# Another owner and order for the first rows of the second attention: sums, roots, casts and the split of row 0's maxima

**Profiler page.** How to read it: one execution, slowest core, us unless ns; L and a number is a source line. 1 busy time by engine, 2 the same in 40 slices (tenths; PEclk the granted TensorE clock), 3 DMA queues, 4 the chain that set the end, 5 groups by cost and what they waited for, 6 DMA issues and landing times.

```text
span 696.0 us, 14054 instructions
## 1 busy us (share of the span) xinstructions
PE 556.7 (80%) x4162; PEld 386.6 (56%) x4162; DVE 466.3 (67%) x1380; ACT 405.0 (58%) x1092; POOL 344.5 (49%) x462
## 2 busy tenths in 40 slices
PE   5995989999999999674477866049888889869886
PEld 4885777777787777454344533035454455425554
DVE  1246477777777787654234554178999999859995
ACT  1246676876666666313323422027888888858886
POOL 3411136666566666656234655476565563234441
PEclk9998899999999999786767997558999999989999
DMA  9869992212000100088899775633222200000001
GB/s 331 305 197 221 279 323 75 80 53 73 31 26 18 45 13 12 10 236 231 248 275 286 138 109 77 136 121 98 63 81 84 84 23 13 0 1 24 30 30 38
DMA packets 57712, 78.56 MB, mean 113 GB/s; under 512 B 10851, under 2 KB 45181, under 8 KB 57536
## 3 DMA queue, kind: packets, MB, share of 16 engines
q1 hardware_dynamic: 42304, 63.18, 29.9%
q0 software_dynamic: 10752, 9.51, 7.7%
q10 hardware_dynamic: 4608, 5.26, 2.8%
HBM read 49.27 MB, written 44.38 MB: 135 GB/s over the span
## 4 chain that ended last, share of the span: by engine, by line
issue 14%; DMA 14%; DVE 13%; POOL 5%; PE 4%; ACT 2%; DVEq 1%; SPq 0%; POOLq 0%; ACTq 0%
DMA summed<-OS,SI 13%; DVE nm L1156 3%; POOL rstd L1648 1%; POOL X L1739 1%; POOL sent L1664 1%; DVE RD L1164 1%; PE PS L751 1%; PE PS L733 1%; PE PS L848 1%; ACT P L1546 1%; DVE M L1237 1%; DVE st L1313 1%; DVE OA L1165 1%; DMA NV<-summed 1%; DVE WOW L1174 1%
## 5 line engine op out<-in xcount | busy, mean ns | idle before, releaser
L1664 POOL DMA_INDIRECT sent<-XR,where x128 | 134.8, 1053 | 45.5 <-issue 39.6
L1408 ACT ACTIVATE P<-PS,nmx 128x128 f32<-128x128 f32 x256 | 91.2, 382 | 21.3 <-DVE nmx L961 21.3
L1546 ACT ACTIVATE P<-PS 128x512 f32<-128x512 f32 x128 | 72.7, 598 | 12.5 <-PE PS L751 10.8
L1713 POOL DMA_INDIRECT summed<-OS,SI x32 | 50.0, 1562 | 57.9 <-issue 24.3
L1156 DVE TENSOR_REDUCE nm<-PS 128x8 f32<-128x1024 f32 x64 | 77.7, 1215 | 1.1 <-PE PS L733 0.7
L511 PE MATMUL PS<-xnT,NV 128*128 128x128 f32 x512 | 61.3, 279 | 0.8 <-ACT xnT L1395 0.8
L562 PE MATMUL PS<-NV,MID 128*128 128x256 f32 x256 | 61.7, 386 | 0.0
L511 PEld LDWEIGHTS PS<-xnT,NV 128*128 128x128 f32 x512 | 60.1, 195 | 2.8 <-issue 1.0
L1408 ACT ACTIVATION_READ_ACCUMULATOR P<-PS,nmx 128x1 f32 x256 | 56.3, 220 | 0.0
L751 PE MATMUL PS<-WOW 120*128 120x512 bf16 x128 | 47.2, 392 | 5.4 <-ACT P L1546 2.8
L1648 POOL TENSOR_TENSOR rstd<-veps,negroot 128x1 f32<-128x1 f32 x48 | 27.8, 578 | 47.1 <-DVE veps L936 41.4
(11 more groups left out here) (238 smaller groups left out, 1251.4 us busy)
## 6 DMA issues: line engine op xcount, KB each, us to landing
NV<-summed SPq DMA_DIRECT2D x32, 256.0 KB, 3.0
sent<-XG SPq DMA_DIRECT2D x1, 5136.0 KB, 31.7
XG<-sent ACTq DMA_DIRECT2D x32, 160.5 KB, 3.4
summed<-YS SPq DMA_DIRECT2D x1, 4224.0 KB, 29.7
WOW<-wgu SPq DMA_DIRECT2D x9, 384.0 KB, 5.0
turned<-KKA SPq DMA_DIRECT2D x16, 192.0 KB, 3.4
WOW<-turned SPq DMA_DIRECT2D x16, 192.0 KB, 2.4
WOW<-fold SPq DMA_DIRECT2D x3, 992.0 KB, 14.3
```

The lines of the kernel that those rows point to most:

```text
L1408: ins = nc.scalar.activation(P[:, u, h, :], bank[h // 4][:, (h % 4) * 128:(h % 4) * 128 + 128], ACT.Exp, bias=nmx[:, u, h:h + 1], accum_ou ...
L1546: nc.scalar.activation(PE1[:, kv, :], bank[4 + kv % 2], ACT.Exp, scale=SCALE1).then_inc(e_ready, 1)
L1664: nc.gpsimd.indirect_dma_start(sent, bass.IndirectOffsetOnAxis(ap=where[:, r, k:k + 1], axis=0), XR[:, r, :], None, bounds_check=E * CAP - ...
L1713: nc.gpsimd.indirect_dma_start(summed[j % 2], bass.IndirectOffsetOnAxis(ap=SI[:, j:j + 1], axis=0), OS[:, j % RING, :], None, bounds_check ...
```

**Starting point.**

| | before |
|---|---|
| time, median of 3 (range) | 696.54 us (695.25 to 698.05) |
| profiled execution, time | 697.8 us |
| profiled execution, span | 696.0 us |
| busy: PE / DVE / ACT / POOL | 556.7 / 466.3 / 405.0 / 344.5 us |
| mean granted TensorE clock | 0.914 |
| first addition of row 0's sums on GpSimd | 450.22 us from the start of the span |
| last DVE cast of row 2's queries | ends at 471.11 us |

**Reference program.**

```python
x = x + _L0_xattn_ref(_layernorm(x, axis=-1), ctx_512, ...)
x = x + _L0_ffn_ref(_layernorm(x, axis=-1), ...)            # y[tok] += g, the experts' outputs summed by token
x = x + _L1_xattn_ref(_layernorm(x, axis=-1), ctx_512, ctx_512)
x = x + _L1_ffn_ref(_layernorm(x, axis=-1), ...)

def _L1_xattn_ref(q, k, v):      # H, KV = 32, 8; D = E // H = 8; G = 4
    scores = jnp.einsum('bkgsd,bktd->bkgst', qh, kh) / sqrt(D)
    weights = jax.nn.softmax(scores, axis=-1)
    out = jnp.einsum('bkgst,bktd->bkgsd', weights, vh)
```

**Change tried.** Rows 0 and 1 of the sums go from GpSimd to VectorE, each right before the `attend1` that needs it. GpSimd begins with the root of row 0; it sums row 2 after the casts of row 1, and row 3 after the casts of row 2, where before each of these sums came one root and one set of casts earlier. At b == -1 VectorE splits row 0's maxima without steps of row 2 between, takes the first maxima of row 1, and only then the statistics of row 2 and `spread`; row 2's query steps follow these.

```diff
@@ VectorE
+            def total(b, u):
+                dve.wait_ge(yl_in[u], 32)
+                hold(dve)
+                link(nc.vector.tensor_tensor(YL[:, u, 0:2, :], YL[:, u, 0:2, :], YL[:, u, 2:4, :], ALU.add))
+                nc.vector.tensor_tensor(X[:, b, :], YL[:, u, 0, :], YL[:, u, 1, :], ALU.add).then_inc(x2_ready, 1)
+
             def attend1(b, u):
...
+                filling = isinstance(b, int) and b == -1
...
-                if query:
+                if query and not filling:
                     dve.wait_ge(x2_ready, b + 4)
                     hold(dve)
                     var = mark(nc.vector.bn_stats(st[:, v, :], X[:, b + 3, :]))
                 if rows:
                     maxima1(b + 1, v, 2)
-                if query:
+                if query and not filling:
                     reach(var)
...
+                if filling:
+                    dve.wait_ge(a_read, b * 4 + 8)
+                    link(nc.vector.tensor_copy(m(0), n))
+                    link(nc.vector.tensor_tensor(n, n, m(0), ALU.subtract))
+                    link(nc.vector.tensor_copy(m(1), n))
+                    nc.vector.tensor_tensor(m(2), n, m(1), ALU.subtract).then_inc(m3_ready, 1)
+                    maxima1(b + 2, u, 0)
+                    dve.wait_ge(x2_ready, b + 4)
+                    hold(dve)
+                    link(nc.vector.bn_stats(st[:, v, :], X[:, b + 3, :]))
+                    hold(dve)
+                    link(nc.vector.bn_aggr(mv[:, v, :], st[:, v, :]))
+                    nc.vector.tensor_scalar(veps[:, v, :], mv[:, v, 1:2], EPS, None, ALU.add).then_inc(var_ready, 1)
+                    spread(b + 1, v)
+                    rows = ahead = False
...
             for b in range(-3, 2):
+                if b < -1:
+                    total(b + 3, (b + 3) % 2)
                 attend1(b, b % 2)
@@ GpSimd
             values1(0, 0)
-            total(0, 0)
             for b in range(3):
-                total(b + 1, (b + 1) % 2)
+                if b > 1:
+                    total(b, b % 2)
                 root(b + B, b % 2)
                 queries1(b, b % 2)
+            total(3, 1)
             total(4, 0)
             for b in range(2):
                 attend1(b, b % 2)
```

**Forecast.** No engine is full: the second attention's pipeline fills, its path alternating between VectorE and GpSimd. A delay of about 1 us, against uncertain transfer time and about 3 us of lead, gave about +0.5 us: 697.0 us, range 694.0 to 699.2.

**Outcome.** The kernel now needs 0.58% more time.

| | before | after |
|---|---|---|
| time, median of 18 runs each (range) | 695.68 us (692.84 to 698.45) | 700.20 us (696.46 to 703.89) |
| ratio after to before, 95% interval | | 1.0058 (1.0040 to 1.0075) |
| profiled execution, span | 696.0 us | 698.3 us |
| first addition of the sums | 450.22 us | 449.10 us |
| from that addition to the end of the span | 245.8 us | 249.2 us |

The changed kernel is slower by about 0.6%, 2.8 to 5.2 us by the interval. The stages ahead of the second attention are not touched, and end at times that differ by some us from one execution to another (the first addition lies between 443.92 and 451.01 us in the six traces of this study). By that count the two spans differ by 3.4 us.

The account below looks back on a forecast made before the run.

Parts of the forecast that it names:

- The likeliest class: Whole kernel: a time within 0.5% of the kernel before, chance 0.89; faster by over 0.5% had 0.06, slower 0.05.
- The early lead: Start of second attention: row 0's root 2.2 us earlier, row 1's normalisation about 2.9, the spread 2.7; not expected to last.
- The path of the loss: VectorE waits some 2 us for row 3's sum on GpSimd; row 3's root comes behind row 5's sum.
- the size of what is left: Row 3's normalisation starts near 478.6 against 476.82 before; after about 0.7 us of slack, a delay of about 1 us.
- two deductions from the delay: About 0.7 us slack in ScalarE's queue from M3 to the spread; then uncertain transfer time and lead, leaving about +0.5 us.
- The second deduction: Uncertain transfer time and about 3 us of lead, set against a delay of about 1 us, giving about +0.5 us.
- The later rows: Rows after the pipeline fills: they hardly give back the delay of about 1 us.

**Why the prediction was wrong.**

The forecast was 697.0 us, half a microsecond above the 696.54 us then known of the kernel before, with a range of 694.0 to 699.2 and 0.89 on a time within 0.5%. Measured were 700.20 us, outside the range and 0.58% above the kernel before (695.68 us in 18 runs). The likeliest class missed by less: the interval of 0.40 to 0.75% reaches below 0.5%.

**The main cause.** The loss is one order on GpSimd: row 3's partial sums are added behind row 2's root and casts. In the kernel before with this one step changed, the time was 700.05 us against 694.28 us, ratio 1.0096; in the changed kernel with this one step put back it was 694.03 us against 694.28 us, ratio 0.999. In the changed kernel row 3's sum ended at 472.67 us, the load of row 5 into the buffer that it freed took 2.99 us, row 5's sum ran from 476.25 us, and row 3's root, queued behind that sum, let VectorE normalise row 3 only at 478.93 us, after a wait of 2.94 us. GpSimd had stood idle for 4.33 us before row 2's root. From the first addition of the sums to the end of the span the changed kernel took 3.4 us more.

**The early lead: right in kind.** The prediction said that row 0's normalisation comes 2.2 us earlier on VectorE's own sum; it came 2.1 us earlier (2.93 us after the first addition, before 5.04). The lead at row 0's spread, the copy of its maxima beside the queries, was forecast as 2.7 us and was 1.8 us. That the lead would not last was right too.

**The path of the loss: right.** The prediction named both links before the result: VectorE waits some 2 us for row 3's sum (1.93 us measured), and row 3's root comes behind row 5's sum. With that root put ahead of row 5's sum, the ratio fell to 1.0018, and 2.08 us of the 3.63 us of delay at row 2's spread were gone, 0.43 us of which that execution already had ahead of the root.

**The step that failed: the size of what is left.** The sum's largest term was too small. The prediction put row 3's normalisation 28.4 us after the first addition, 1.8 us later than before. It came at 29.83 us, 3.2 us later. Of the missing 1.4 us, about 1.1 us stood already at row 2's normalisation (18.97 against 17.9 forecast). Most of them arose at row 1, whose normalisation came at 8.40 where 7.3 was forecast: VectorE's sum of row 1 took 1.68 us (453.63 to 455.31) where 1.1 us was assumed, while GpSimd worked beside it, and after the end of row 1's root VectorE started 0.47 us later, where at row 0 it took 0.03 us. That gap recurs in all four traces with the sums on VectorE and is not explained. The other 0.3 us lies between row 3's sum and its normalisation, where the load and row 5's sum stand. From the end of row 3's sum to the start of row 5's it took 3.6 us; the prediction called the transfer time uncertain and gave no number for it, though the page before has a row for these loads, 3.0 us from issue to landing.

**The other step that failed: two deductions from the delay.** The prediction took 0.7 us off for a slack between the split of a row's maxima and its spread, and about half a microsecond more for the uncertain transfer time and the early lead, and so came from 1.8 us down to 0.5 us. The slack was there, but only once: the delay was 3.2 us at row 3's normalisation and 2.4 us at row 1's spread. Then 1.2 us came back: it was 3.3 us at row 0's outputs and 3.6 us at row 2's and row 3's spreads. In between, TensorE had stood 3.90 us waiting for row 1's split maxima, and from row 1's spread to row 0's outputs, which come behind that step on TensorE, its granted clock was 0.52, against 1.00 before. Four matmuls for the scores took 1.03 us instead of 0.61 us there, and the stretch 2.85 us instead of 2.00 us. With row 3's sum back in its place it was 2.00 us at a clock of 1.00; in the three other kernels of this study (the split interleaved as before, row 3's root put first, and the kernel before with row 3's sum late), where TensorE had waited 2.5 to 3.2 us, it was 3.11 to 3.23 us at 0.50 to 0.73. No run changed the clock alone. The second deduction was not a term of the profile at all: the lead had been used up in the prediction's own working, and a margin on an uncertain time belongs in the range and not in the sum. With the delay at row 3's normalisation left as forecast, the sum would have been near 698.3 us; with the measured one, near 700 us.

**The later rows.** The prediction said that the later rows hardly give the delay back, and they did not. The delay shrank from 3.63 us at row 2's spread to 2.63 us at row 15's, but this is another effect. From row 2's spread to row 15's all four traces with the first sums on VectorE took 119.4 to 119.5 us, with and without the delay, and the two without these sums on VectorE took 120.4 and 120.5 us. What shortens these rows is not shown. To the end of the span the delay was 3.4 us.

**The rival causes.** With the maxima of row 0 interleaved as before and all else changed, the kernel took 699.82 us, ratio 1.0087: the new order of that split is not the cause. The sums on VectorE are not either, since the kernel with both of them, the new split and row 2's sum still behind row 1's casts, but row 3's sum in its old place, ran at 0.999. What they won is small and not clear of noise. In that trace 2.1 us of lead at row 0's normalisation were down to 0.8 us at row 2's spread (38.56 us after the first addition, against 39.39), and the whole was 2.0 us shorter from the first addition to the end, but the interval of the ratio, 0.9968 to 1.0012, includes 1.

**What to carry to other kernels.**

In a pipeline that fills, the place of a sum in an engine's order also sets when its buffer is loaded again and what queues behind the sum that reads that buffer; follow a moved step through the buffer to the second use of it, here two rows on. An engine that is idle in front of a root is the place for the next sum: row 3's sum was moved behind the casts here, while 4.33 us lay free ahead of the root. And when a chain worked out from rows gives a delay, keep its size, look for a row for every transfer in it, and put doubts into the range.

**What the runs showed of the hardware that was not expected.**

VectorE and GpSimd slowed each other when they worked on SBUF at the same time. Alone, VectorE's addition of 128 x 256 took 0.42 us; beside a GpSimd operation on two SBUF tensors it took 0.77 us, and that GpSimd operation took 1.10 us instead of the 0.66 us that it took for row 2. GpSimd's timeline after the change, against VectorE's sum from 453.63 to 455.31 us:

```profile
453.51 0.45 POOL L1774 CAST FAB<-xq 128x256 bf16<-128x256 f32 x1
453.93 1.10 POOL L1777 TENSOR_TENSOR FAB<-xq,FAB 128x256 bf16<-128x256 f32 x1
```

The two seem to take turns: VectorE's second addition began at 454.54 and ended 0.28 us after GpSimd's operation ended at 455.03. The Trainium skill, "SBUF — State Buffer", section "Who interferes with whom", says that a VectorE instruction with two SBUF inputs contends with GpSimd instructions that read SBUF, and that whoever holds the shared ports keeps them for the whole instruction. These rows agree with it to within 0.14 us: 0.42 us counted from the end of GpSimd's operation would end at 455.45, an estimate, and the addition ended at 455.31. With row 3's root put first, a VectorE cast of 128 x 256 beside a GpSimd sum took 1.34 us instead of 0.29 us; the same section lists casts among the operations that can take the shared pair, and this row agrees as well.
